# Moving one shared embedding table wholly to the gathers, and tile 2's layers between tile 3's last units

### Which function is being tuned?

```python
e = jnp.stack([tbl_0[ids[:, 0]], ..., tbl_25[ids[:, 25]]], axis=1)      # 512 x 26 x 128
combined = jnp.concatenate([dense[:, None, :], e], axis=1)              # 512 x 27 x 128
inter = jnp.einsum('bfd,bgd->bfg', combined, combined)
z = jnp.concatenate([dense, inter[:, iu, ju]], axis=1)                  # 351 pairs a row
h = jnp.concatenate([z, dense], axis=1)                                 # 607 columns
h = jnp.maximum(h @ W_top1 + b_top1, 0.0)                               # 512
h = jnp.maximum(h @ W_top2 + b_top2, 0.0)                               # 256
y = h @ W_top3
```

### Which lines change?

Table 0 leaves the list of looked-up tables: ten are looked up instead of eleven, and sixteen are gathered for all rows. Every tile's wide unit then has four gathers; before, those of tiles 2 and 3 had three. There are 64 gathers instead of 62. The second lookup group holds one table of 512 columns instead of a table of 512 and half a table of 256. The orders of ScalarE, VectorE, SyncE and TensorE are written anew around that, with units' transposes at other places among the lookups. In TensorE's order at the end, tile 2's second half of layer 1 and its layer 2 stand before tile 3's second and third gram products; before, layer 2's second half stood behind the last gram products.

```diff
-ONEHOT = [2, 0, 5, 3, 4, 9, 10, 17, 18, 20, 22]
-SHARED = 1
+ONEHOT = [2, 5, 3, 4, 9, 10, 17, 18, 20, 22]
 NOH = len(ONEHOT)
-GROUPS = [(0,), (1, 2), (3, 4), (5, 6)]
-PAIRS_OF_LAST = [(7, 8), (9, 10)]
+GROUPS = [(0,), (1,), (2, 3), (4, 5)]
+PAIRS_OF_LAST = [(6, 7), (8, 9)]
...
-SPREAD = 3
+SPREAD = 2
...
-GATHERED.insert(3, ONEHOT[SHARED])
 NGA = len(GATHERED)
 NWIDE = 4
...
-UNIT_DMAS = [NWIDE, NWIDE, NWIDE - 1, NWIDE - 1]
...
-PACED = 27
+PACED = 26
...
-    UNITS.append((tile, None, 0, UNIT_DMAS[tile]))
+    UNITS.append((tile, None, 0, NWIDE))
...
             for k in range(3):
                 load_table(1, k)
-                load_table(2, k)
...
             high_part(1, 0)
-            high_part(2, 0)
...
             low_part(1, 0)
             one_hots(1, 0, 1)
-            low_part(2, 0)
             let_gathers_in(5)
             one_hots(1, 1, 2)
             low_part(1, 1)
             let_gathers_in(6)
-            low_part(2, 1)
...
             lookup(0, 0, 8)
-            lookup(1, 0, 5)
+            lookup(1, 0, 10)
             unit_transpose(0)
-            lookup(1, 5, 10)
+            lookup(2, 0, 4)
             unit_transpose(1)
-            lookup(2, 0, 8)
+            lookup(2, 4, 8)
             unit_transpose(2)
...
             zt_transpose(2)
             layer1_first_half(2)
             unit_transpose(17)
+            layer1_second_half(2)
             gram_products(3, 0)
+            layer2(2, 0, 2)
             unit_transpose(18)
+            layer2(2, 2, 4)
             gram_products(3, 1)
-            layer1_second_half(2)
+            unit_transpose(19)
             gram_products(3, 2)
-            unit_transpose(19)
-            layer2(2, 0, 2)
             unit_transpose(20)
             last_layer1_dense(2)
             gram_products(3, 3)
-            layer2(2, 2, 4)
             last_layer1_dense(0)
```

More of the change, by code:

```diff
@@ L15 @@
 E = Q // R
-ONEHOT = [2, 0, 5, 3, 4, 9, 10, 17, 18, 20, 22]
-SHARED = 1
+ONEHOT = [2, 5, 3, 4, 9, 10, 17, 18, 20, 22]
 NOH = len(ONEHOT)
-ROWS = [1000] + [1250] * 2 + [1000] * 8
-GROUPS = [(0,), (1, 2), (3, 4), (5, 6)]
-PAIRS_OF_LAST = [(7, 8), (9, 10)]
+ROWS = [1000, 1250] + [1000] * 8
+GROUPS = [(0,), (1,), (2, 3), (4, 5)]
+PAIRS_OF_LAST = [(6, 7), (8, 9)]
 LAST = PAIRS_OF_LAST[0] + PAIRS_OF_LAST[1]
 HALF_B = B // 2
-CHUNKS = [8] + [10] * 2 + [8] * 8
+CHUNKS = [8, 10] + [8] * 8
 LAST_K = [rows - P * (chunks - 1) for rows, chunks in zip(ROWS, CHUNKS)]
@@ L35 @@
 HALF_START = [GROUP_START[-1], GROUP_START[-1] + LAST_CHUNKS]
-PIECES = [[(0, 2), (2, 4), (4, 8)]] + [[(0, 2), (2, 6), (6, 10)]] * 2 + [[(0, 8)]] * 8
+PIECES = [[(0, 2), (2, 4), (4, 8)]] + [[(0, 2), (2, 6), (6, 10)]] + [[(0, 8)]] * 8
 PIECE_ORDER = [(i, k) for g in GROUPS + PAIRS_OF_LAST for k in range(len(PIECES[g[0]])) for i in g]
 OH_BUFS, ID_BUFS = 8, 3
-SPREAD = 3
+SPREAD = 2
 OUT_GROUPS = len(GROUPS)
@@ L61 @@
 LOOKUPS = ONEHOT
-LAST_SLOT = LAST[0] - 1
-IN_SLOTS = ONEHOT[:SHARED] + ONEHOT[SHARED + 1:LAST[0]] + [ONEHOT[pair[j]] for j in range(2) for pair in PAIRS_OF_LAST]
+LAST_SLOT = LAST[0]
+IN_SLOTS = ONEHOT[:LAST[0]] + [ONEHOT[pair[j]] for j in range(2) for pair in PAIRS_OF_LAST]
 SLOTS = [t + 1 for t in IN_SLOTS] + [0] + [t + 1 for t in GATHERED]
-DENSE_SLOT = NOH - 1
+DENSE_SLOT = NOH
 DMAS = NGA // PER_DMA - 1
@@ L70 @@
 GATHER_SLOT = WIDE_SLOT + NWIDE
-SHARED_SLOT = WIDE_SLOT + NWIDE - 1
-UNIT_DMAS = [NWIDE, NWIDE, NWIDE - 1, NWIDE - 1]
-assert DMAS == NWIDE - 1
 ROW_BUFS = 7
@@ L193, in tower @@
         ps_last = [[ps[:, 2 + 2 * half + j].rearrange("d (i b) -> d i b", i=2) for j in range(2)] for half in range(2)]
-        ps_ids = [ps[:, 6], ps[:, 7], ps[:, 3]]
+        ps_ids = [ps[:, 6], ps[:, 7]]
         ps_dense = ps[:, 6]
@@ L241, in columns @@
         def columns(g):
-            return slice(HALF_B if SHARED in GROUPS[g] else 0, len(GROUPS[g]) * B)
+            return slice(0, len(GROUPS[g]) * B)
         def ids_of(g):
@@ L332, in _ @@
                 load_table(1, k)
-                load_table(2, k)
             sp.wait_ge(ids_real_ready, 1)
             load_ids(2)
+            load_table(2, 0)
+            sp.dma_start(dense_sb[:, :, :], dense.rearrange("(t p) d -> p t d", p=P)).then_inc(dense_landed, 16)
             load_table(3, 0)
-            sp.dma_start(dense_sb[:, :, :], dense.rearrange("(t p) d -> p t d", p=P)).then_inc(dense_landed, 16)
+            load_ids(3)
             load_table(4, 0)
-            load_ids(3)
             load_table(5, 0)
+            load_ids(4)
             load_table(6, 0)
-            load_ids(4)
             load_table(7, 0)
+            load_ids(5)
             load_table(8, 0)
-            load_ids(5)
             load_table(9, 0)
-            load_table(10, 0)
             sp.dma_start(w1_dense_sb[:, :, :], w1_dense.rearrange("(k p) n -> p k n", p=P)).then_inc(w1_landed, 16)
@@ L369, in copy_ids @@
                 act.wait_ge(ids_spread, i + 1)
-                nc.scalar.activation(ids_rep[:, (i + 1) // 2, (i + 1) % 2 if i else 0, :], ps_ids[i],
+                nc.scalar.activation(ids_rep[:, i, 0, :], ps_ids[i],
                                      ACT.Copy).then_inc(ids_rep_ready, 1)
@@ L386, in lookup_evacuate @@
                     step = nc.scalar.activation(slot_of_all_rows(a, 0, B), ps_lookup[g][:, 0], ACT.Copy)
-                elif SHARED in GROUPS[g]:
-                    nc.scalar.activation(slot_of_all_rows(SHARED_SLOT, HALF_B, B), ps_lookup[g][:, 0, HALF_B:B], ACT.Copy)
-                    step = nc.scalar.activation(slot_of_all_rows(a + 1, 0, B), ps_lookup[g][:, 1], ACT.Copy)
                 else:
@@ L473, in _ @@
             copy_ids(1)
-            copy_ids(2)
             high_part(1, 0)
-            high_part(2, 0)
             act.wait_ge(minus_row_no_ready, 1)
@@ L479, in _ @@
             high_part(1, 1)
-            high_part(2, 1)
             high_part(1, 2)
-            high_part(2, 2)
             lookup_evacuate(0)
             act_one_hot(1, 8)
+            high_part(2)
+            act_one_hot(1, 9)
             high_part(3)
-            act_one_hot(1, 9)
+            unit_evacuate(0)
             high_part(4)
-            unit_evacuate(0)
+            act_one_hot(2, 6)
             unit_evacuate(1)
             high_part(5)
-            act_one_hot(2, 6)
-            high_part(6)
             act_one_hot(2, 7)
@@ L495, in _ @@
             unit_evacuate(2)
+            high_part(6)
             high_part(7)
-            high_part(8)
             act_one_hot(3, 7)
@@ L501, in _ @@
             unit_evacuate(4)
+            high_part(8)
             high_part(9)
-            high_part(10)
             lookup_evacuate(3)
@@ L508, in _ @@
             last_evacuate(0, 1, 0, P)
-            unit_evacuate(6)
             last_evacuate(0, 0, P, HALF_B)
             last_evacuate(0, 1, P, HALF_B)
+            unit_evacuate(6)
             unit_evacuate(7)
@@ L691, in _ @@
             let_gathers_in(6)
-            low_part(2, 1)
             one_hots(1, 2, 4)
             let_gathers_in(7)
-            one_hots(1, 4, 5)
+            one_hots(1, 4, 6)
             low_part(1, 2)
             let_gathers_in(8)
-            low_part(2, 2)
-            one_hots(1, 5, 6)
+            one_hots(1, 6, 8)
             let_gathers_in(9)
-            one_hots(1, 6, 8)
+            low_part(2, 0)
             let_gathers_in(10)
+            one_hots(2, 0, 1)
             low_part(3, 0)
@@ L704, in _ @@
             let_gathers_in(11)
-            one_hots(2, 0, 1)
+            one_hots(2, 1, 3)
+            let_gathers_in(12)
+            one_hots(2, 3, 5)
+            let_gathers_in(13)
+            one_hots(2, 5, 6)
             low_part(4, 0)
[L707 to L710, removed]
             let_gathers_in(14)
-            one_hots(2, 5, 6)
             low_part(5, 0)
             let_gathers_in(15)
-            low_part(6, 0)
@@ L716, in _ @@
[L716 to L721, removed]
+            one_hots(3, 0, 2)
+            let_gathers_in(16)
+            one_hots(3, 2, 4)
+            let_gathers_in(17)
+            one_hots(3, 4, 6)
+            let_gathers_in(18)
+            one_hots(3, 6, 7)
+            low_part(6, 0)
             let_gathers_in(19)
-            one_hots(3, 6, 7)
@@ L724, in _ @@
             low_part(7, 0)
             let_gathers_in(20)
-            low_part(8, 0)
[L727 to L732, removed]
+            last_one_hots(0, 0, 2)
+            let_gathers_in(21)
+            last_one_hots(0, 2, 4)
+            let_gathers_in(22)
+            last_one_hots(0, 4, 6)
+            let_gathers_in(23)
+            last_one_hots(0, 6, 7)
@@ L733, in _ @@
+            low_part(8, 0)
             let_gathers_in(24)
-            last_one_hots(0, 6, 7)
+            last_one_hots(0, 7, 8)
             low_part(9, 0)
[L736 to L739, removed]
+            let_gathers_in(26)
             last_one_hots(1, 0, 8)
@@ L793, in lookup @@
```

(8 more changed lines are left out.)

### What does the profiler show before the change?

How to read it: one execution, slowest core, us unless ns; L and a number is a source line. 1 busy time by engine, 2 the same in 40 slices (tenths; PEclk the granted TensorE clock), 3 DMA queues, 4 the chain that set the end, 5 groups by cost and what they waited for, 6 DMA issues and landing times.

```text
span 102.3 us, 3552 instructions
## 1 busy us (share of the span) xinstructions
PE 94.2 (92%) x1524; PEld 80.4 (79%) x1524; DVE 59.6 (58%) x127; ACT 51.5 (50%) x100; POOL 65.9 (64%) x72
## 2 busy tenths in 40 slices
PE   3999799979999999999999999999899999999971
PEld 3878476748878889899889898798889878878950
DVE  4499897699999997799306003821402740207532
ACT  4688979669999909926002524061340526025200
POOL 4678777877877777877777777777777777000000
PEclk9999999999999999999999999999999999999999
DMA  1899999999548999921222222222122122100000
GB/s 24 240 226 340 341 335 345 347 348 333 180 157 314 359 317 246 288 61 42 48 58 72 48 61 59 53 51 58 51 58 58 51 51 56 27 6 0 6 0 1
DMA packets 8582, 14.62 MB, mean 143 GB/s; under 512 B 1861, under 2 KB 5173, under 8 KB 8567
## 3 DMA queue, kind: packets, MB, share of 16 engines
q1 hardware_dynamic: 6577, 10.32, 32.0%
q0 software_dynamic: 1984, 4.07, 15.1%
q10 hardware_dynamic: 6, 0.01, 0.0%
HBM read 14.39 MB, written 0.00 MB: 141 GB/s over the span
## 4 chain that ended last, share of the span: by engine, by line
PE 63%; ACT 9%; DMA 8%; POOL 7%; issue 6%; DVE 5%; SPq 0%; POOLq 0%; ACTq 0%; DVEq 0%
PE ps L849 12%; PE ps L873 9%; PE ps L943 7%; POOL rows L292 7%; PE ps L818 7%; DMA raw<-in_tbl 6%; PE ps L840 6%; PE ps L822 6%; PE ps L798 4%; PE ps L801 4%; PE ps L866 3%; ACT hi L380 3%; PE ps L926 3%; ACT onehot L405 2%; DMA ids_sb<-in_ids_gather 2%
## 5 line engine op out<-in xcount | busy, mean ns | idle before, releaser
L292 POOL DMA_INDIRECT rows<-in_gather_tables,index x62 | 64.9, 1046 | 19.9 <-issue 17.7
L798 PE MATMUL ps<-onehot,hi 128*128 128x512 f32 (+4 forms) x60 | 23.4, 398 | 1.8 <-DVE onehot L562 1.2
L801 PE MATMUL ps<-onehot,lo 128*128 128x512 f32 (+4 forms) x60 | 22.8, 386 | 0.2 <-DVE lo L545 0.2
L431 ACT ACTIVATE feat<-ps 128x384 f32<-128x384 f32 (+2 forms) x17 | 8.4, 492 | 22.3 <-PE ps L840 22.3
L562 DVE TENSOR_SCALAR onehot<-ids_rep,row_no 128x1024 fp32r<-128x1024 int32 (+2 forms) x28 | 17.1, 658 | 2.5 <-ACT ids_rep L370 1.3
L818 PE MATMUL ps<-onehot,hi 128*128 128x256 f32 (+1 forms) x64 | 16.6, 297 | 0.2 <-DVE onehot L578 0.2
L798 PEld LDWEIGHTS ps<-onehot,hi 128*128 128x128 f32 (+2 forms) x60 | 11.7, 195 | 5.7 <-DVE onehot L562 2.7
L822 PE MATMUL ps<-onehot,lo 128*128 128x256 f32 (+1 forms) x64 | 15.7, 282 | 0.0
L545 DVE TENSOR_TENSOR lo<-raw,hi 128x1024 fp32r<-128x1024 f32 (+2 forms) x17 | 14.6, 870 | 1.3 <-ACT hi L380 0.7
L849 PE MATMUL ps<-feat 128*26 128x26 f32 x1024 | 13.2, 191 | 0.9 <-ACT feat L431 0.4
L849 PEld LDWEIGHTS ps<-feat 128*26 128x26 f32 x1024 | 10.9, 103 | 3.9 <-issue 1.9
(11 more groups left out here) (60 smaller groups left out, 92.2 us busy)
## 6 DMA issues: line engine op xcount, KB each, us to landing
raw<-in_tbl SPq DMA_DIRECT2D x8, 448.0 KB
ids_rep<-in_ids_oh SPq DMA_DIRECT2D x4, 512.0 KB, 6.6
rows<-in_gather_tables,index POOLq DMA_INDIRECT x62
w_pairs_sb<-in_w_pairs SPq DMA_DIRECT2D x1, 702.0 KB
raw<-in_tbl SPq DMA_DIRECT2D x3, 192.0 KB
raw<-in_tbl SPq DMA_DIRECT2D x4, 128.0 KB, 2.7
raw<-in_tbl SPq DMA_DIRECT2D x2, 256.0 KB, 4.8
w_dense_sb<-in_w_dense SPq DMA_DIRECT2D x1, 512.0 KB
```

Of the source, the lines that this page charges most:

```text
L292: pool.indirect_dma_start(out=rows[:, u % ROW_BUFS, m, :], out_offset=None, in_=gather_tables, in_offset=bass.IndirectOffsetOnAxis(ap=inde ...
L798: nc.tensor.matmul(out, hi[0:k, RING_AT[i] + c], matrix, start=(c == 0), stop=False)
L801: last = nc.tensor.matmul(out, lo[0:k, RING_AT[i] + c], matrix, start=False, stop=(c == CHUNKS[i] - 1))
```

### How long did it take before?

| what | value |
|---|---|
| time, median of 3 runs | 103.9 us (103.62 to 104.65) |
| profiled execution: its time, its span | 104.12 us, 102.3 us |
| PE busy | 94.2 us (92%) x1524 |
| DVE busy | 59.6 us (58%) x127 |
| ACT busy | 51.5 us (50%) x100 |
| POOL busy | 65.9 us (64%) x72 |
| POOL, idle before a gather | 19.9 us, of it 17.7 "issue" |
| granted TensorE clock | 1.0 |

### What did the forecast say?

TensorE was taken to set the pace up to about 80 us, and the gathers then the end. Gains of 0.3 us there and 0.4 us from early gathers made 103.9 - 0.7 = 103.2 us, range 102.2 to 104.3.

### Faster or slower?

Slower: a run takes 2.5% more time than it did.

The changed kernel takes 106.69 us (median, 106.36 to 107.39) beside 104.06 us for the kernel before: ratio 1.0249, 95% interval 1.0204 to 1.0295. The profiled execution took 106.44 us, with a span of 104.6 us against 102.3.

A forecast was written before the change was run, and what follows sets the result against it.

The forecast's parts named there:

- would reach the last unit some 2.1 us earlier: TensorE up to the last unit: half a table's lookup goes, 2.3 us, two added transposes give back about 0.2; near 88.7 us.
- The gathers, not TensorE, now set the end.: At the end: two more gathers at 1.25 us land the last at 90.5 us; last transpose 0.3 us earlier than 90.77.
- Their excess: Early gathers, up to 39.64 us: 26 x 0.15 = 4.0 us over 1.25 us each; a tenth, 0.4 us, expected back.
- Moving tile 2's second layer ... shortens the end by almost nothing.: At the end: the moved layer fills waits for gathers; turning and packing run on VectorE and ScalarE anyway; almost no gain.
- The strongest way to the other side: Early gathers gain nothing, last units land 1 us later than worked out, TensorE stands still between them: 104.6 us.

The follow-up runs named there:

- ScalarE's new order: The changed kernel with ScalarE's two one-hot matrices of the third lookup group ahead of the high part of table 6: 105.81 us, ratio 1.0131.

### Why was the prediction wrong?

I forecast 103.2 us, a little faster; 106.69 us was measured. The main cause: the time taken from TensorE was lost again in the front, where loads and ScalarE set the pace, and two new losses on TensorE's path came on top. With tile 2's layers put back to their old places among tile 3's gram products the kernel took 105.72 us, 0.97 us less. With eleven tiny matmuls besides, it took 104.75 us, another 0.97 less (0.8 us, when both are compared with the kernel before measured beside them). The product of these matmuls is never read and they run while TensorE is idle; what they change is the count of instructions ahead of the gram products, by 22 loads and 22 matmuls. What is left, the table's move with the new orders of the front, is 0.8% slower than the kernel before (ratio 1.0076, 1.0052 to 1.0100).

- **TensorE sets the pace up to about 80 us, so it "would reach the last unit some 2.1 us earlier".** This is the step that failed first. TensorE reached the last unit 2.27 us later, at 93.04 instead of 90.77 us. The work left TensorE as forecast (its busy time fell by 1.9 us), but in the first 30 us TensorE was not the bound. In the kernel before, the chain of waits runs over a table load of 6.40 us and then ScalarE up to 29.54 us, and only from there over TensorE. In the changed kernel TensorE waits 1.0 us for a one-hot of ScalarE, which was itself behind a table load, and 1.1 us for a one-hot of VectorE, which is held to the count of gathers. It came to the fourth lookup group 0.65 us earlier, not 2.1. With ScalarE's one-hots moved ahead of the part that waits for a load, TensorE was 0.95 us earlier still near 29 us, but longer waits for VectorE's low part (0.6 us) and one-hot (0.7 us) left 0.4 at 47 us. A busy share near 90% in the slices of the front hid that.
- **What the prediction left out: TensorE's own instructions.** In and just behind the first gram products, 128 tiny matmuls in a row, the changed kernel stalls for 1.03 and 0.26 us with no wait for data that the profile names. The stalls end at the 344th and the 472nd weight load, 128 loads apart, and 2.9 and 2.4 us after a packet of the instruction queue began to move. Eleven tiny matmuls ahead of them, in a time when TensorE was idle, removed both and brought the last unit's transpose from 93.04 to 91.81 us. That kernel was still slower, 107.87 us: a stall of 1.35 us came up in the last gram products at the 1,482nd load, 2.9 us after such a packet, and the granted clock fell to 0.50 behind it. Five tiny matmuls made the first stall 1.68 us, at the 344th load again (108.14 us). So taking away or adding matmuls far ahead of the gram products changes the time there. All twelve such stalls in the six profiles that have them, 0.16 to 1.68 us long, end 2.35 to 2.90 us after a packet of the instruction queue began to move. That TensorE waits there for its instructions is my reading of this and of the counts; the profile names no such wait.
- **"The gathers, not TensorE, now set the end."** Wrong by the failure of the first step. The stream itself was read nearly right: the last gather was issued by 88.29 us, where 89.1 less 0.4 was forecast (the early gathers gave back 0.84 us). Their excess was miscounted, without harm: 26 starts have 25 gaps, so 36.49 us make 1.46 us each and an excess of 5.2 us, not 4.0. But the last unit was transposed at 93.04 us, 3.5 us after the last bytes moved, and no transpose waited. Only when the old end, the eleven tiny matmuls and ScalarE's new order came together did one unit wait for its gather, for 3.01 us, in a profiled execution of 108.02 us.
- **"Moving tile 2's second layer ... shortens the end by almost nothing."** Together with the second half of layer 1, which was moved with it, it lengthens the end by 0.97 us: that is what putting both back gained. I took layer 2 behind the last gram products as free, which it was before, since VectorE and ScalarE turn and pack then; I didn't follow that ahead of them it is on the path, unless TensorE waits for gathers there. It didn't wait, so the layers only delayed the gram products, and TensorE then stood idle for 0.84 us behind them.
- **The strongest way to the other side** was given as late gathers, 104.6 us. The slowdown came from elsewhere: the gathers were early.

What stays open is the 0.8% that the table's move still costs with the old end and the eleven tiny matmuls. That trace shows TensorE 0.5 us ahead of the kernel before at 56 us and 0.46 us behind it at tile 3's third unit, with two more transposes (0.2 us) and small gaps between the gram products in the way. Two of the gaps, 0.16 us in tile 2's gram products and 0.28 us at the end, are the stalls at the 978th and the 1,482nd load. So part of the 0.8% may be the same cost; the gaps were not tried apart.

### What carries over to other kernels?

Before giving a removed operation its full time, follow the chain of waits through its stretch: an engine that is 90% busy there can still be fed by others. A filler pays only where the engine would have stood still; moved ahead of the operation that starts the last chain, it costs about its length (0.97 us here, where the four matmuls of layer 2 moved ahead of the last gram products took 1.03). Where long runs of tiny matmuls stand in a program, a change far ahead can bring up or take away stalls at "issue" there (0.16 to 1.68 us in these runs). A stall that stays at the same count of loads when work is added ahead of it should be told apart, by a shift with unread work, from what the change itself is worth.

### What did the runs show of the hardware that I had not expected?

- TensorE stalled by 0.16 to 1.68 us in or just behind runs of 26-column gram products, 128 of which took 1.78 us, and at the same counts of loads in every run that stalled there: at the 344th and the 472nd in the changed kernel, with the old end, with ScalarE's new order and with five tiny matmuls, which put ten more loads ahead; at the 978th and the 1,482nd with eleven tiny matmuls, under either end. Each stall ended 2.35 to 2.90 us after a packet of the instruction queue began to move. How fast the packets follow each other doesn't decide alone: in the changed kernel those at 48.34 and 52.43 us are 4.09 us apart, and both have a stall behind them; those at 60.70 and 64.79 us are 4.09 us apart too, without one.
- The granted clock fell behind idle time: to 0.50 behind a stretch of 4 us in which TensorE was busy for 1.72 us, and to 0.57 on average over the 4 us behind a stretch of 4 us with 1.30 us busy; it stayed at 1.00 behind the stall of 1.03 us in the changed kernel. In the first of these, 22 matmuls, partly at the lower level, took 3.85 instead of 2.62 us.
- A packet of instructions goes along with late gathers. In the run that waited for a gather, 4.16 us lie between the start of the issue (84.01 us) and the release (88.17 us), where the DMA view of 80 to 92 us has 2.5 us from issue to landing. Only 30 packets moved in that gather's burst, from 85.66 to 86.18 us, where other bursts have 32; at 86.06 us a packet of 16 KB of instructions had begun to move, for 0.89 us, and the missing two came with the next bursts, which have 66 instead of 64. The kernel before shows the same near 86.7 us (30, then 34). That the one packet held up the others is likely from this, but was not tried apart.
